# A top-4 graph layer: the last row tile with 970 early columns in three pieces and 384 late ones

## The edit

One late column block moves to the early part, which now has three pieces (512, 330 and 128 columns); the late part has two (256 and 128). The maxima of all columns are written directly in front of the candidates, and the replacement covers the four lowest of these eight maxima, the candidates and the late columns; the two memsets of a large constant are gone. TensorE's plus blocks of a late piece run as soon as this piece is scaled, with shorter runs of `keep_clock` between them. The normalise of row tile 9 of the order stands ahead of the last plus product instead of ahead of the late pieces.

```diff
--- before.py
+++ after.py
@@ -41,14 +41,13 @@
     at = {t: n + 1 for n, t in enumerate(ORDER)}
     FILLS = [(0, 0, 8), (0, 8, 16), (1, 0, 8), (1, 8, 16), (0, 16, BH + BL), (1, 16, BH + BL)]
 
-    NLATE = 4
+    NLATE = 3
     NE = N - NLATE * P
-    LAST_CHUNKS = [(0, 0, 0, BANK), (0, BANK, BANK, NE), (0, 2 * BANK, NE, N - P), (1, 0, N - P, N)]
-    EARLY = 2
-    BIG = 3.0e38
-    LATE = 4 + 8
+    LAST_CHUNKS = [(0, 0, 0, BANK), (0, BANK, BANK, NE - P), (0, 2 * BANK, NE - P, NE), (1, 0, NE, N - P), (1, BANK, N - P, N)]
+    EARLY = 3
+    LATE = 8 + 8
     RUN = LATE + N - NE
-    KEEP_UP = 24
+    KEEP_UP = (7, 5, 7)
     SEQ = [*range(T - 3), T - 1, T - 3, T - 2]
     QS = T - 3
     STRIP = 32
@@ -102,7 +101,6 @@
         b_row = sb("b_row", [P, C], fp32)
         top = sb("top", [P, 8], fp32)
         tops = sb("tops", [P, EARLY, 8], fp32)
-        sel = sb("sel", [P, 8], fp32)
         late_w = sb("late_w", [P, TOPK], fp32)
         idx = sb("idx", [P, 2, 8], u32)
         wgt = sb("wgt", [P, 2, TOPK], fp32)
@@ -467,7 +465,8 @@
             take_std(T - 2)
             for h in range(2):
                 act.wait_ge(late_tp_ready, h + 1)
-                nc.scalar.activation(late_t[:, 2 * h:2 * h + 2, :], late_tp[h][:, :, :],
+                n = min(2, NLATE - 2 * h)
+                nc.scalar.activation(late_t[:, 2 * h:2 * h + n, :], late_tp[h][:, 0:n, :],
                                      ACT.Copy).then_inc(late_t_ready, 1)
             take_std(T - 1)
 
@@ -694,7 +693,6 @@
                 if q >= 1:
                     combine(q - 1)
 
-            nc.vector.memset(late[:, 0:4], BIG)
             dve.wait_ge(first_order, 3)
 
             def finish_chunk(c, place):
@@ -710,28 +708,35 @@
                 then(nc.vector.max(tops[:, c, :], last[:, a:z_]))
                 if c == 0:
                     normalise(T - 3)
-            then(nc.vector.max(late[:, 4:LATE], tops[:, :, :]))
+            then(nc.vector.max(late[:, 8:LATE], tops[:, :, :]))
             dve.wait_ge(z_used, T - 2)
-            nc.vector.max_index(idx[:, (T - 1) % 2, :], late[:, 4:LATE], last[:, 0:NE]).then_inc(picked, 1)
+            nc.vector.max_index(idx[:, (T - 1) % 2, :], late[:, 8:LATE], last[:, 0:NE]).then_inc(picked, 1)
             combine(T - 2)
-            normalise(T - 2)
+
+            def finish_late(c, n):
+                g, to, a, z_ = LAST_CHUNKS[c]
+                place = late[:, LATE + a - NE:LATE + z_ - NE]
+                dve.wait_ge(last_chunk, c + 1)
+                then(nc.vector.scalar_tensor_tensor(out=place, in0=acc[:, g, to:to + z_ - a],
+                                                    scalar=t1s[:, :], in1=place, op0=ALU.mult, op1=ALU.add))
+                nc.vector.tensor_tensor(place, place, row_a[:, a:z_], ALU.mult).then_inc(late_ready, 1)
+                dve.wait_ge(late_ready, n)
 
             dve.wait_ge(diag_added, 2)
-            finish_chunk(2, late[:, LATE:RUN - P])
-            then(nc.vector.max(late[:, RUN:RUN + 8], late[:, 4:RUN - P]))
-            finish_chunk(3, late[:, RUN - P:RUN])
-
-            nc.vector.max(sel[:, :], late[:, RUN - P:RUN + 8]).then_inc(late_ready, 1)
-            dve.wait_ge(late_ready, 1)
-            then(nc.vector.memset(sel[:, TOPK:8], BIG))
-            nc.vector.match_replace(kept, sel[:, :], late[:, 0:RUN], 0.0).then_inc(kept_ready, 1)
+            finish_late(EARLY, 1)
+            then(nc.vector.max(late[:, RUN:RUN + 8], late[:, 8:RUN - P]))
+            finish_late(EARLY + 1, 2)
+            then(nc.vector.max(late[:, 0:8], late[:, RUN - P:RUN + 8]))
+            nc.vector.match_replace(kept[:, 4:RUN], late[:, 0:8], late[:, 4:RUN], 0.0).then_inc(kept_ready, 1)
             dve.wait_ge(kept_ready, 1)
             i, s = SEQ[-1], (T - 1) % 2
-            then(nc.vector.tensor_tensor(late_w[:, :], late[:, 4:4 + TOPK], kept[:, 4:4 + TOPK], ALU.subtract))
+            then(nc.vector.tensor_tensor(late_w[:, :], late[:, 8:8 + TOPK], kept[:, 8:8 + TOPK], ALU.subtract))
             then(nc.vector.tensor_scalar(wgt[:, s, :], late_w[:, :], G[:, i:i + 1], None, ALU.mult))
             dve.wait_ge(o_stored[s], 16 * ((T - 1) // 2))
             src = xres[:, i, :]
             for k in range(TOPK):
+                if k == TOPK - 1:
+                    normalise(T - 2)
                 dve.wait_ge(z_landed[s][k], 16 * ((T - 1) // 2 + 1))
                 then(nc.vector.scalar_tensor_tensor(out=o[:, s, :], in0=z[:, s, k, :], scalar=wgt[:, s, k:k + 1],
                                                     in1=src, op0=ALU.mult, op1=ALU.add))
@@ -932,25 +937,32 @@
             def keep_clock(n):
 
                 for _ in range(n):
-                    nc.tensor.matmul(acc[:, 0, BANK:BANK + P], ident[:, :], ident[:, :], start=True, stop=True)
+                    nc.tensor.matmul(acc[:, 0, 2 * BANK:2 * BANK + P], ident[:, :], ident[:, :], start=True, stop=True)
 
             pe.wait_ge(identf_ready, 2)
             pe.wait_ge(picked, T)
-            keep_clock(KEEP_UP)
+
+            def late_block(b_, source, sign, first):
+                return nc.tensor.matmul(late_tp[b_ // 2][:, b_ % 2, :], source[:, LATE + b_ * P:LATE + (b_ + 1) * P],
+                                        sign[:, :], start=first, stop=not first)
+
+            keep_clock(KEEP_UP[0])
             pe.wait_ge(late_ready, 1)
-            for b_ in range(NLATE):
-                nc.tensor.matmul(late_tp[b_ // 2][:, b_ % 2, :], late[:, LATE + b_ * P:LATE + (b_ + 1) * P], identf[:, :],
-                                 start=True, stop=False)
+            for b_ in range(NLATE - 1):
+                late_block(b_, late, identf, True)
+            keep_clock(KEEP_UP[1])
+            pe.wait_ge(late_ready, 2)
+            late_block(NLATE - 1, late, identf, True)
+            keep_clock(KEEP_UP[2])
             pe.wait_ge(kept_ready, 1)
             for b_ in range(NLATE):
-                done = nc.tensor.matmul(late_tp[b_ // 2][:, b_ % 2, :], kept[:, LATE + b_ * P:LATE + (b_ + 1) * P],
-                                        minus[:, :], start=False, stop=True)
-                if b_ % 2 == 1:
+                done = late_block(b_, kept, minus, False)
+                if b_ % 2 == 1 or b_ == NLATE - 1:
                     done.then_inc(late_tp_ready, 1)
             pe.wait_ge(y_late_landed, 16)
             for h in range(2):
                 pe.wait_ge(late_t_ready, h + 1)
-                for b_ in range(2 * h, 2 * h + 2):
+                for b_ in range(2 * h, min(2 * h + 2, NLATE)):
                     done = nc.tensor.matmul(late_sum, late_t[:, b_, :], y_late[:, b_, :],
                                             start=b_ == 0, stop=b_ == NLATE - 1)
             done.then_inc(late_sum_ready, 1)
```

## The computation

```python
S = laplacian(A)                    # A is 1354 x 1354; D^-1/2 A D^-1/2
S = I + sigmoid(theta[0]) * S + sigmoid(theta[1]) * (S @ S)
S = laplacian(S)
rank = argsort(argsort(-S, axis=-1), axis=-1)
S = S * where(rank < 4, 1, 0)       # the four largest of each row stay
y = (S @ x) @ W.T + b               # x is 1354 x 64
out = layernorm(x + y, axis=-1)
```

## Baseline

| What | us |
|---|---|
| Median of three executions | 218.55 (218.45 to 218.62) |
| The profiled execution: its own time | 218.24 |
| The profiled execution: its span | 216.3 |
| TensorE busy / VectorE busy | 210.8 / 164.4 |
| Products of the 384-column piece: 32 from 201.01, of the 128-column one: 32 from about 206.05 | 5.0 and 1.8 |
| VectorE on 512 columns: scale and add, column scale, max | 0.74, 0.69, 0.70 |
| VectorE on 384 columns: the same | 0.61, 0.56, 0.57 |
| VectorE on 128 columns: the same | 0.35, 0.29, 0.30 |
| Replacement over 524 columns, from 209.58 | 0.69 |
| The four plus products, from 210.76 | 1.25 |

### Profiler output for the unedited kernel

The page is one execution under the profiler, slowest core; times in us unless marked ns, Lnnn a source line. Parts: engine busy times, 40 slices in busy tenths (PEclk is TensorE's granted clock), DMA queues, the critical chain, the costliest instruction groups (busy, mean ns, idle before and its releaser), DMA issues.

```text
span 216.3 us, 3718 instructions
## 1 busy us (share of the span) xinstructions
PE 210.8 (97%) x1402; PEld 118.2 (55%) x1402; DVE 164.4 (76%) x290; ACT 51.5 (24%) x68; POOL 80.5 (37%) x108
## 2 busy tenths in 40 slices
PE   7999999999999999999999999999999999999993
PEld 6855555545555555555555555555568655546692
DVE  2897987089931999549999999999449149599984
ACT  4698889131002000002020020120020361100001
POOL 4557597010005000004683664745701502615350
PEclk9999999999999999999999999999999999999998
DMA  6999993999909900160000000100100100000010
GB/s 226 380 407 308 229 197 75 152 181 195 210 21 209 204 0 0 26 167 6 18 18 20 18 20 12 26 18 18 27 6 3 33 10 0 20 13 18 16 35 6
DMA packets 34410, 19.20 MB, mean 89 GB/s; under 512 B 31268, under 2 KB 31496, under 8 KB 34396
## 3 DMA queue, kind: packets, MB, share of 16 engines
q1 hardware_dynamic: 31198, 16.74, 32.4%
q0 software_dynamic: 1408, 1.44, 2.8%
q10 hardware_dynamic: 1790, 0.83, 1.5%
HBM read 11.83 MB, written 0.71 MB: 58 GB/s over the span
## 4 chain that ended last, share of the span: by engine, by line
PE 97%; ACT 1%; DVE 1%; issue 0%; POOL 0%; POOLq 0%; DVEq 0%
PE acc L780 85%; PE acc L864 4%; PE acc L751 2%; PE acc L858 2%; PE tp L768 1%; PE acc L935 1%; PE acc L873 1%; PE acc L942 1%; PE acc L954 1%; ACT RT L374 0%; PE acc L946 0%; PE acc L793 0%; PE acc L871 0%; DVE row_b L663 0%; ACT std L435 0%
## 5 line engine op out<-in xcount | busy, mean ns | idle before, releaser
L780 PE MATMUL acc<-RH,RT 128*128 128x512 f16 (+3 forms) x651 | 143.4, 348 | 0.2 <-ACT RT L374 0.2
L780 PEld LDWEIGHTS acc<-RH,RT 128*128 (+1 forms) x651 | 62.8, 98 | 58.4 <-issue 0.7
L780 PE MATMUL acc<-RL,RT 128*128 128x512 f16 (+4 forms) x341 | 85.5, 347 | 0.0
L342 POOL DMA_INDIRECT row_b<-y_scratch,idx x44 | 50.4, 1145 | 82.0 <-DVE idx L634 68.8
L780 PEld LDWEIGHTS acc<-RL,RT 128*128 (+3 forms) x341 | 33.0, 97 | 30.4
L416 ACT ACTIVATE prod<-acc,t1s 128x1354 f32<-128x1354 f32 x8 | 11.1, 1386 | 54.0 <-PE acc L780 33.9
L611 DVE SCALAR_TENSOR_TENSOR prod<-A,c,prod 128x1354 f32<-128x1354 f32 (+1 forms) x9 | 14.5, 1610 | 11.9 <-ACT prod L425 6.0
L571 DVE SCALAR_TENSOR_TENSOR row_a<-A,row_b 128x1354 bf16<-128x1354 f32 (+1 forms) x11 | 16.5, 1565 | 8.0 <-DMA row_b<-col_scratch 8.0
L627 DVE TENSOR_TENSOR prod<-prod,row_a 128x1354 f32<-128x1354 f32 (+5 forms) x14 | 17.7, 1268 | 5.6 <-DMA row_a<-col_scratch 5.1
L571 DVE SCALAR_TENSOR_TENSOR row_b<-A,row_a 128x1354 bf16<-128x1354 f32 (+1 forms) x11 | 16.5, 1569 | 6.4 <-DMA row_a<-col_scratch 6.4
L508 DVE SCALAR_TENSOR_TENSOR RL<-A,rdS,RH 128x1354 f16<-128x1354 f32 (+1 forms) x11 | 18.2, 1658 | 3.8 <-ACT RH L359 3.3
(11 more groups left out here) (124 smaller groups left out, 154.6 us busy)
## 6 DMA issues: line engine op xcount, KB each, us to landing
A<-adj_dram SPq DMA_DIRECT2D x8, 677.0 KB, 11.7
row_a<-col_scratch SPq DMA_DIRECT2D x2, 677.0 KB, 5.2
row_b<-y_scratch,idx POOLq DMA_INDIRECT x44, 2.4
row_b<-col_scratch SPq DMA_DIRECT2D x1, 677.0 KB, 5.6
A<-adj_dram SPq DMA_DIRECT2D x2, 320.0 KB, 4.5
prod<-xt_dram SPq DMA_DIRECT2D x1, 384.0 KB, 4.2
A<-adj_dram ACTq DMA_DIRECT2D x1, 357.0 KB, 3.6
A<-adj_dram SPq DMA_DIRECT2D x1, 357.0 KB, 6.2
```

What stands on the lines that cost most here:

```text
L342: pool.indirect_dma_start(z[0:P, q % 2, k, :], None, y_dram[:, :], bass.IndirectOffsetOnAxis(ap=idx[0:P, q % 2, k:k + 1], axis=0)).then_in ...
L780: last = nc.tensor.matmul(acc[0:m, place, to:to + z_ - a], RT[0:rows_k, block_k, bass.ds(i * P, m)], moving[0:rows_k, k, a:z_], start=k == ...
```

## On the chip

Run time stayed within half a per cent, down by 0.14%.

The kernel takes 218.06 us (median of 20 executions, 217.91 to 218.44) against 218.41 us of the kernel before (20 executions, 218.15 to 218.62). The ratio is 0.9986, with a 95% interval of 0.998 to 0.9993: faster by 0.35 us, small but clear of the noise. The profiled execution took 218.06 us, with a span of 216.1 us.

The account below looks back on a forecast made before the run. VectorE was taken to set the pace at the end. The replacement's -0.07 us, late_sum's -0.37 and the chain's overrun of +0.12 gave about -0.3 us, so 218.2 us, range 217.7 to 218.75.

Parts of the forecast that it names:

- The replacement on VectorE would end 0.07 us earlier: On VectorE up to the replacement, added and removed work would sum to about -0.07 us, ending it near 210.2.
- The move: On VectorE, taking the normalise of row tile 9 and its 0.36 us deviation wait away would save 0.78 us.
- The early 128 columns: The new early piece would take VectorE about 1.0 us, plus some 0.2 us waiting for TensorE.
- the late 256: The late 256-column piece on VectorE would take about 1.45 us, where the 384-column piece took 1.84.
- the search: VectorE's index search over 970 instead of 842 columns would add 0.15 us.
- Three late blocks would bring late_sum 0.37 us closer to the replacement: Behind the replacement, one pair of fp32 products less (0.27 us) and a shorter second copy would save 0.37 us.
- the shorter second copy: Behind the replacement, a shorter second copy was counted in the 0.37 us by which late_sum comes closer.
- The normalise between the plus products would make VectorE's chain the last, by 0.12 us: The moved normalise (0.52 us) between third and fourth plus product would exceed the remaining 0.40 us slack by 0.12.
- the sum behind the replacement: Behind the replacement, late_sum 0.37 us closer and VectorE's chain overrunning by 0.12 us: -0.37 + 0.12.
- The last gather would land just in time: Issued near 209.5 us, it would land near 211.9 after 2.4 us, before the fourth plus product near 212.2.
- The rival: The last gather takes 3.2 us, lands at 212.75 and gives 218.9 us; slower overall was given 0.17.

## Looking back

### Why the prediction was right

The forecast of 218.2 us, most likely within 0.2% of before, stood 0.14 us above the measured 218.06, and its range of 217.7 to 218.75 held it. The forecast gain was 0.3 us; the traces show 0.30 us at the addition of late_sum, the executions 0.35. The main cause: the normalise of row tile 9 no longer stands, with its wait for the deviation, ahead of the late pieces on VectorE. With only the normalise put back, the changed kernel took 218.89 us, 0.83 us more, and the addition came 0.91 us later. The rest of the change costs 0.83 us of this up to the end of the replacement, and gives 0.22 us back behind it, where TensorE multiplies three late blocks instead of four.

The steps, one by one (times are counted from the first scale of the last row tile where the two kernels are compared):

- **The replacement on VectorE would end 0.07 us earlier** (the terms as written add to 0.06). It ended 0.08 us earlier. Both sides of this sum were larger than forecast. The move frees 0.91 us, not 0.78: the late piece starts 0.10 us after the start of the aggregate, before this has ended. The rest costs 0.83 us, not 0.7, read as the replacement's end with the normalise put back (12.85 us) against before (12.02). The early 128 columns took 1.04 us and a wait of 0.23, the late 256 took 0.41 less than the 384 (1.43 against 1.84), and the search 0.13 more, all near the forecast. A term was missing: the plus products of row tile 9, behind the search, took some 0.10 us longer (1.34 us against 1.25), and why stays open. That the two errors cancel was luck.
- **Three late blocks would bring late_sum 0.37 us closer to the replacement.** It is 0.22 us (2.29 us against 2.51). The term that was wrong is the shorter second copy, put at 0.10: ScalarE's copy is indeed shorter (two in 0.55 us, not 0.83), but TensorE runs its last six products without a gap, as it ran the eight before, so the second copy was never waited for. What is saved is the pair of products alone, 0.85 us for six against 1.08 for eight, where 0.27 was forecast.
- **The normalise between the plus products would make VectorE's chain the last, by 0.12 us.** This step failed. The normalise costs 0.42 us there (the fourth product starts at 212.20 us instead of 211.78, where the reciprocal now starts), not 0.52, since the fourth product overlaps the scaling in front of it. And late_sum came later than forecast. VectorE's chain had 0.77 us of slack before; less 0.22 and 0.42 that leaves 0.13, which is what lies between the end of the fourth product and the addition (212.48 to 212.61). With the normalise moved behind the last aggregate VectorE waited 0.29 us for TensorE, and the addition stood still: late_sum is last. The forecast of the sum behind the replacement came out by luck, as two errors cancelled: -0.37 and +0.12 were forecast, -0.22 was measured.
- **The last gather would land just in time.** It was issued at 209.57 us (forecast 209.5) and landed 2.4 us later, near 212.0, some 0.2 us before the fourth product starts. The rival was a landing after 3.2 us, near 212.8, which the fourth product would have waited for. It did not come about: the last gather took 2.4 us in this kernel and in three variants of it. But in the kernel before it was the last gather itself that took 3.2 us, and after the change the second one took 3.5. No run shows what makes one gather slower than its neighbours, so that the last one was fast was luck as well.

The parts of the change do not add up. Moving the normalise alone, in the kernel before, gave 218.18 us against 218.38: VectorE could have come 0.88 us sooner to the late columns, but TensorE's 384-column piece was ready only 0.72 us after that, and 0.14 us was left at the replacement. So VectorE set the pace here by a margin of 0.16 us only. The rest of the change without this move loses 0.5 us. Together they give 0.35 us, since most of the 0.83 us that the new pieces cost falls into the time in which VectorE would have waited: the replacement ends only 0.06 us later than with the move alone. With the 0.22 us behind it, the rest of the change adds 0.16 us to the move by the traces, about half of the gain; the times of the two kernels, 218.06 and 218.18, do not separate them. Running the plus products of both late pieces together at the end changed nothing (218.04 us): ScalarE's first copy starts 0.80 us after the end of the replacement in either order.

Why three pieces cost more than two shows in the column scale, which took 0.29, 0.42 and 0.56 us for 128, 256 and 384 columns: 128 and 256 together are 0.71 us against 0.56 for 384. That is 0.15 us for the split; the scale and add pays 0.20 (0.35 and 0.46 against 0.61), the max 0.15 (0.29 and 0.43 against 0.57). The Trainium skill, page "VectorE: DVE Perf Modes", section "The TRN2 errata", gives an fp32 addition of two tensors (N + 151)/0.96 ns for N columns. Worked out from this formula, an estimate for 128, 256 and 384 columns is 0.29, 0.42 and 0.56 us; the trace agrees. The same section says that many small tiles pay a fixed latency each, and a single large one once.

### What to carry to other kernels

Work that nobody waits for, such as the normalise of the previous tile, belongs behind the operations on which the last result depends, or into a wait that is there anyway; but what that frees counts only as far as the producer is ready. Here the move alone freed 0.88 us and 0.14 reached the replacement, as TensorE held back the rest; cutting the pieces anew used that time for other columns, and so shortened what comes behind the replacement. So look at when the other engine delivers before counting a move at its full length. And when one chain behind a fork gets shorter, work out the other's end to the same precision: here both ended within 0.02 us, and a run that shortened one of them settled which was last.

### What the runs showed of the hardware

An operation on VectorE that waits for no result of the one before it started before that one had ended: the late piece 0.10 us after the start of an aggregate of 0.18, the fourth plus product 0.22 us after the start of a scaling of 0.31. An operation that waits for its predecessor's result started some 0.04 us after that had ended (a column scale from 209.02 for 0.29, then the max at 209.35). So an independent operation put into a chain cost less here than its row says.

A whole normalise of 128 rows and 64 columns fitted into the wait for ScalarE's last square root without moving the end: between the start of the last aggregate and the last reciprocal lie 0.54 us with it and without it.

The four gathers of the last tile, issued every 1.25 us, did not land equally fast. With 842 early columns the first and the last took 3.0 and 3.2 us, and 3.0 and 3.3 with the normalise moved; with 970 early columns it was the second, with 3.0 to 3.5 us in four traces, and the others took 2.3 to 2.7. The cause stays open.
